# Attention matmuls of an audio tower: per-sequence products on the two diagonal 64x64 quarters of the array

## The diff under test

Each per-sequence product becomes two matmuls, one per half of the batch, with 64 rows of contraction (45 for the transposes and weighted values) and 64 columns of the array: half 0 on rows and columns 0 to 63, half 1 on rows and columns 64 to 127. Outputs keep the layout of the chunk, half above half. Keys, queries and scores then stay plain 128x360 tiles, so `diag` and `twice` and their zeros go away, `pT` has half the size, and each evacuation is one 128x360 instruction: of k on VectorE alone (before half on ScalarE), of the transposes on ScalarE alone (before two of 45x180 on each engine), of the Sin of q one for two, of the second attention's scores one for two. GpSimd's product into `twice` and three of its memsets are left out. The transposes are now products with the identity, two tiles of PSUM become one.

```diff
-    readers = {"k": 2}
...
-        after = drains[b] + readers.get(tile[0], 1)
+        after = drains[b] + 1
...
-                                   ("k", 4, 5), ("s", 5, 7), ("v", 5, 5), ("pta", 7, 5), ("ptb", 7, 5),
-                                   ("pv", 8, 10)):
+                                   ("k", 4, 5), ("s", 5, 7), ("v", 5, 5), ("pt", 7, 5), ("pv", 8, 10)):
...
-        diag = sb("diag", CHUNKS, CB, HALVES, TOK)
-        v = sb("v", CHUNKS, CJ, HALVES, D)
+        k = sb("k", CHUNKS, HALVES, CW)
+        v = sb("v", CHUNKS, CB, D)
...
-        pT = sb("pT", CHUNKS, CB, 2, TOK)
+        pT = sb("pT", CHUNKS, HALVES, CW)
...
+        keys = [slice(D * h, D * h + TOK) for h in range(HALVES)]
...
             def values(t, x, weight):
...
                 for b in range(CB):
-                    j, s = b // 2, b % 2
-                    last = mm(bank[plan[t][0]][half[s], j * P:j * P + P], x[:, c, b * TOK:b * TOK + D],
-                              weight, start=True, stop=True)
+                    for h in range(HALVES):
+                        last = mm(bank[plan[t][0]][half[h], b * D:(b + 1) * D], x[half[h], c, b * TOK:b * TOK + D],
+                                  weight[half[h], half[h]], start=True, stop=True)
...
-            def products(t, stationary, diagonal):
+            def products(t, stationary, moving):
...
                 for b in range(CB):
-                    j, s = b // 2, b % 2
-                    last = mm(bank[plan[t][0]][half[s], 2 * j * TOK:2 * (j + 1) * TOK],
-                              stationary[:, c, b * TOK:b * TOK + D], diagonal[:, c, b, :, :], start=True, stop=True)
+                    for h in range(HALVES):
+                        last = mm(ps(t, half[h])[:, b * TOK:(b + 1) * TOK], stationary[half[h], c, b * TOK:b * TOK + D],
+                                  moving[half[h], c, b * TOK:(b + 1) * TOK], start=True, stop=True)
...
-            def weighted_values(t, pairs):
+            def weighted_values(t):
...
-                for j in range(CJ):
+                for b in range(CB):
                     for h in range(HALVES):
-                        last = mm(bank[plan[t][0]][half[h], 2 * j * TOK:2 * (j + 1) * TOK],
-                                  v[:, c, j, h, :], pairs[:, c, HALVES * j + h, :, :], start=True, stop=True)
+                        last = mm(ps(t, half[h])[:, b * TOK:(b + 1) * TOK], v[keys[h], c, b, :],
+                                  pT[keys[h], c, 0, b * TOK:(b + 1) * TOK], start=True, stop=True)
...
                 if live(s - 7):
                     c = s - 7
-                    for i in range(2):
-                        pe.wait_ge(p_ready[i], c + 1)
-                    for j, n in enumerate(("pta", "ptb")):
-                        claim(pe, (n, c))
-                        for i in range(4):
-                            g = 4 * j + i
-
-                            last = nc.tensor.transpose(bank[plan[(n, c)][0]][:, i * P:i * P + P],
-                                                       twice[:, c, g].rearrange("p i m -> p (i m)"), w("ident"))
-                        last.then_inc(full((n, c)), 1)
+                    t = ("pt", c)
+                    pe.wait_ge(p_ready, c + 1)
+                    claim(pe, t)
+                    for b in range(CB):
+                        for h in range(HALVES):
+                            last = mm(ps(t, half[h])[:, b * TOK:(b + 1) * TOK], e[keys[h], c, b * TOK:b * TOK + D],
+                                      w("ident", D * h, TOK, keys[h]), start=True, stop=True)
+                    last.then_inc(full(t), 1)
...
# ScalarE
-                    act.wait_ge(constants, CONSTANTS)
-                    arrived(act, ("k", c))
-                    f(diag[half[1], c, :, 1, :], ps(("k", c), half[1]).rearrange("p (b t) -> p b t", t=TOK),
-                      ACT.Identity, bias=w("bk", rows=half[1])).then_inc(free(("k", c)), 1)
...
-                    arrived(act, ("pta", c))
-                    for r in range(2):
-                        rows = slice(D * r, D * r + TOK)
-                        last = f(pT[rows, c, 0:4, r, :],
-                                 bank[plan[("pta", c)][0]][rows, :].rearrange("p (g s n) -> p g s n", s=2, n=D)[:, :, r, 0:TOK],
-                                 ACT.Copy)
-                    last.then_inc(free(("pta", c)), 1)
+                    arrived(act, ("pt", c))
+                    f(pT[:, c, 0, :], ps(("pt", c)), ACT.Copy).then_inc(free(("pt", c)), 1)
...
-                for h in range(HALVES):
-                    last = f(diag[half[h], c, :, h, :], qf[half[h], c, 0:CW].rearrange("p (b t) -> p b t", t=TOK),
-                             ACT.Sin, bias=w("sbias", rows=half[h]), scale=PI)
-                last.then_inc(qf_ready, 1)
+                f(qf[:, c, 0:CW], qf[:, c, 0:CW], ACT.Sin, bias=w("sbias"), scale=PI).then_inc(qf_ready, 1)
...
# GpSimd
-            pool.memset(twice[:, :, :, :, TOK:D].rearrange("p c g i m -> p (c g i) m"), 0.0).then_inc(constants, 1)
-            for t in (diag, pT):
-                pool.memset(t[:, :, :, :, :], 0.0).then_inc(constants, 1)
...
-            for c in each:
-                pool.wait_ge(inv_ready, c + 1)
-                pool.tensor_tensor(twice[:, c, :, 1, 0:TOK], e[:, c, 0:CW].rearrange("p (g m) -> p g m", m=TOK),
-                                   rinv[:, c, :].rearrange("p (g o) -> p g o", o=1).broadcast_to([P, CB, TOK]),
-                                   ALU.mult).then_inc(p_ready[1], 1)
...
# VectorE
-                    ts(diag[half[0], c, :, 0, :], ps(("k", c), half[0]).rearrange("p (b t) -> p b t", t=TOK),
-                       w("bk", rows=half[0]), None, ALU.add).then_inc(free(("k", c)), 1)
+                    ts(k[:, c, 0, :], ps(("k", c)), w("bk"), None, ALU.add).then_inc(free(("k", c)), 1)
...
-                    tt(twice[:, c, :, 0, 0:TOK], ec, across(rinv[:, c, :], TOK), ALU.mult).then_inc(p_ready[0], 1)
-                if live(s - 7):
-                    c = s - 7
-                    arrived(dve, ("ptb", c))
-                    for r in range(2):
-                        rows = slice(D * r, D * r + TOK)
-                        last = nc.vector.tensor_copy(
-                            pT[rows, c, 4:8, r, :],
-                            bank[plan[("ptb", c)][0]][rows, :].rearrange("p (g s n) -> p g s n", s=2, n=D)[:, :, r, 0:TOK])
-                    last.then_inc(free(("ptb", c)), 1)
+                    tt(ec, ec, across(rinv[:, c, :], TOK), ALU.mult).then_inc(p_ready, 1)
...
                     arrived(dve, t)
-                    for r in range(2):
-                        rows = slice(D * r, D * r + TOK)
-                        last = tt(pT[rows, s, :, r, :], ps(t, rows).rearrange("p (g n) -> p g n", n=TOK),
-                                  w("causal", rows=rows).rearrange("p (o n) -> p o n", o=1).broadcast_to([TOK, CB, TOK]),
-                                  ALU.mult)
-                    last.then_inc(free(t), 1)
+                    tt(pT[:, s, 0, :].rearrange("p (b n) -> p b n", n=TOK), ps(t).rearrange("p (b n) -> p b n", n=TOK),
+                       w("causal").rearrange("p (o n) -> p o n", o=1).broadcast_to([P, CB, TOK]),
+                       ALU.mult).then_inc(free(t), 1)
```

More of the change, by code:

```diff
@@ L233, in audio_tower_kernel @@
         hh, hlo = xs[:, 0, 0], xs[:, 0, 1]
-        twice = hid[:, :, :, :].rearrange("p u i n -> p (u i n)")[:, 0:CHUNKS * CB * 2 * D].rearrange(
-            "p (c g i m) -> p c g i m", c=CHUNKS, g=CB, i=2)
         k1, kf, q1, qf = x1, x1, e, e
@@ L240, in audio_tower_kernel @@
         h3, x4, s1, s2, gT, res = h1, x1, z, (h0, h01), xs[:, 1, 0], h2
-        ge = pT[:, :, :, :, :].rearrange("p c b h t -> p (c b h t)").rearrange("p (u i n) -> p u i n", u=2, i=4)
-        e2 = diag[:, :, :, :, :].rearrange("p c b h t -> p (c b h t)").rearrange("p (u i n) -> p u i n", u=2, i=4)
+        ge = pT[:, :, :, :].rearrange("p (u c) i n -> p u (c i) n", u=2)
+        e2 = k[:, :, :, :].rearrange("p (u c) i n -> p u (c i) n", u=2)
         def w(name, lo=0, n=None, rows=slice(0, P)):
@@ L251, in audio_tower_kernel @@
         out_stored = sem("out_stored")
-        CONSTANTS = 9
+        CONSTANTS = 6
         constants = sem("constants")
@@ L260, in audio_tower_kernel @@
         inv_ready = sem("inv_ready")
-        p_ready = [sem(f"p{i}_ready") for i in range(2)]
+        p_ready = sem("p_ready")
         stats_ready, bn_step, bn_rstd, y_ready = (sem(n) for n in ("stats_ready", "bn_step", "bn_rstd", "y_ready"))
@@ L430, in _ @@
                     evacuated(pe, ("k", c))
-                    products(("s", c), q, diag)
+                    products(("s", c), q, k[:, :, 0, :])
                     evacuated(pe, "fold")
-                    values(("v", c), x1, Wvl[:, :])
+                    values(("v", c), x1, Wvl)
                 if live(s - 7):
                     c = s - 7
-                    for i in range(2):
```

(33 more changed lines are left out.)

## What the kernel has to compute

```python
# layer 0 attention (B=64, n=m=45, d=64), on the layernorm of h
q = x @ Wq + bq
k = x @ Wk + bk
v = x @ Wv + bv
score = jnp.einsum('bnd,bmd->bnm', q, k) / 64
score = jax.nn.softmax(score, axis=2)
attn = jnp.einsum('bnm,bmd->bnd', score, v)
h = attn @ Wl + bl                      # then a batch norm over all tokens, relu, + x
...
# layer 1 attention: phases of keys and queries, a causal sum in time
key_phase = tanh(tanh(x @ kw1.T + kb1) @ kw2.T + kb2) * PI      # 32 features
query_phase = tanh(tanh(x @ qw1.T + qb1) @ qw2.T + qb2) * PI
value = x @ vw.T + vb
mem_real = jnp.cumsum(cos(key_phase)[..., None] * value[:, :, None, :], axis=1)
mem_imag = jnp.cumsum(sin(key_phase)[..., None] * value[:, :, None, :], axis=1)
retrieved = jnp.sum(mem_real * cos_q + mem_imag * sin_q, axis=2)
return retrieved / sqrt(positions * 32)
```

## Baseline

| what | value |
|---|---|
| time, median of 3 runs | 163.48 us (163.37 to 164.03) |
| the profiled execution's own time | 163.45 us, span 161.4 us |
| granted TensorE clock | 1.00 |
| TensorE busy (matmul / weight load) | 149.7 us, 93% / 97.8 us |
| VectorE, ScalarE, GpSimd busy | 89.5, 104.6, 35.9 us |
| chain that ended last | PE 66%, ACT 13%, DVE 12% |
| first attention, from scores to weighted values | about 21 to 42 us |
| second attention, the same | about 97 to 109 us |

### Profiler output for the unedited kernel

The page is one execution under the profiler, slowest core; times in us unless marked ns, Lnnn a source line. Parts: engine busy times, 40 slices in busy tenths (PEclk is TensorE's granted clock), DMA queues, the critical chain, the costliest instruction groups (busy, mean ns, idle before and its releaser), DMA issues.

```text
span 161.4 us, 2944 instructions
## 1 busy us (share of the span) xinstructions
PE 149.7 (93%) x1092; PEld 97.8 (61%) x1092; DVE 89.5 (55%) x228; ACT 104.6 (65%) x215; POOL 35.9 (22%) x46
## 2 busy tenths in 40 slices
PE   7999899986998699999999899899899999999992
PEld 7635476775644496658555568765568847466440
DVE  0023654998685988315123179853299754656441
ACT  3066997564569786346249999968979853636250
POOL 8900231446902592202020000002420000000000
PEclk9999999999999999999999999999999999999999
DMA  5993000000001775000000000000663001001011
GB/s 141 447 418 142 0 4 0 0 4 2 2 0 36 184 202 135 0 0 0 0 0 4 0 0 0 4 0 6 140 148 80 0 4 46 0 5 45 0 46 46
DMA packets 4669, 9.24 MB, mean 57 GB/s; under 512 B 688, under 2 KB 3888, under 8 KB 4528
## 3 DMA queue, kind: packets, MB, share of 16 engines
q1 hardware_dynamic: 4512, 8.68, 17.3%
q10 hardware_dynamic: 144, 0.38, 0.7%
HBM read 4.64 MB, written 0.74 MB: 33 GB/s over the span
## 4 chain that ended last, share of the span: by engine, by line
PE 66%; ACT 13%; DVE 12%; issue 4%; SPq 2%; DMA 1%; DVEq 0%
PE bank L625 7%; PE bank L532 6%; ACT lnv L658 5%; ACT rstd L662 4%; PE bank L602 4%; PE bank L354 3%; PE bank L603 3%; PE bank L382 3%; PE bank L642 3%; PE bank L592 3%; PE bank L556 3%; PE bank L498 3%; PE bank L389 3%; PE bank L632 3%; PE bank L408 2%
## 5 line engine op out<-in xcount | busy, mean ns | idle before, releaser
L909 DVE TENSOR_TENSOR x<-bank,rstd 128x360 f32<-128x360 f32 x16 | 8.5, 532 | 16.5 <-ACT rstd L662 16.5
L858 POOL TENSOR_TENSOR q<-x,e 128x360 fp32r<-128x360 f32 x8 | 7.6, 960 | 40.3 <-ACT e L667 40.3
L354 PE MATMUL bank<-sq,W 128*128 128x360 f32 x40 | 15.9, 484 | 0.0
L652 ACT ACTIVATE sq<-bank 128x360 f32<-128x360 f32 x16 | 7.5, 467 | 10.3 <-PE bank L348 8.2
L816 ACT ACTIVATE hid<-bank,W 128x360 f32<-128x360 f32 x18 | 9.4, 575 | 7.2 <-PE bank L603 6.9
L827 ACT ACTIVATE diag<-bank,W 128x360 f32<-128x360 f32 x16 | 9.0, 562 | 7.5 <-PE bank L625 4.4
L658 ACT ACTIVATE lnv<-bank,eps 128x360 f32<-128x360 f32 x20 | 11.2, 559 | 2.4 <-PE bank L354 1.6
L1222 DVE TENSOR_TENSOR pT<-bank,diag 128x360 f32<-128x360 f32 x16 | 7.8, 528 | 7.3 <-PE bank L632 7.3
L498 PE MATMUL bank<-xs,w1s 128*128 128x360 f32 x32 | 10.4, 346 | 1.4 <-DMA xs<-q 1.2
L625 PE MATMUL bank<-hid,W 128*64 128x360 f32 x64 | 11.4, 477 | 0.0
L602 PE MATMUL bank<-xs,e1s 128*128 128x360 f32 x32 | 11.1, 348 | 0.0
(11 more groups left out here) (188 smaller groups left out, 334.9 us busy)
## 6 DMA issues: line engine op xcount, KB each, us to landing
W<-wpack SPq DMA_DIRECT2D x1, 2474.0 KB, 11.3
xs<-e SPq DMA_DIRECT2D x8, 180.0 KB, 3.0
xs<-q SPq DMA_DIRECT2D x16, 90.0 KB, 2.3
X<-xblk SPq DMA_DIRECT2D x3, 368.0 KB, 5.6
xs<-e SPq DMA_DIRECT2D x8, 90.0 KB, 2.2
out<-X SPq DMA_DIRECT2D x4, 180.0 KB, 1.9
W<-wpack SPq DMA_DIRECT2D x1, 451.0 KB, 5.2
X<-xblk ACTq DMA_DIRECT2D x1, 368.0 KB, 4.0
```

The costliest lines, as they stand in the source:

```text
L354: mm(ps(t), w("mean"), sq[:, c, :], start=True, stop=True).then_inc(full(t), 1)
```

## Forecast, written ahead of the run

It took TensorE, nearly unbroken in both attentions, as the bound, though VectorE closes the first's chain up to 36.27 us; +4.4 (second) and +2.3 (first) make +6.7, less 1.3: 168.9 us, 8 times in 10 between 160.5 and 172.5.

## On the chip

The edit hardly moved the run time (+0.41%).

The changed kernel takes 164.12 us where the kernel before took 163.39 us in the same comparison: ratio 1.0041, 95% interval 1.0025 to 1.0058. It is slower by about 0.7 us, an eighth of what was forecast. Times are medians of all executions of a kernel; ratios leave out its slow ones, more than 1.5% above its fastest.

The account below looks back on a forecast made before the run.

Parts of the forecast that it names:

- a record of few columns costs 38 ns: Both attentions: short records cost about 38 ns, so 32 records take 1.2 us, 0.55 us more for each of 16 groups.
- values and transposes: Values groups go from 0.92 to 1.2 us, 0.3 us more, eight times; a group of transposes from 1.06 to 1.2 us.
- the way to the other side: Rival: tiles with own rows run side by side, 20 ns a record, only relief left: 160.7 us; chance of faster 0.30.
- the relief of the other engines: First attention: VectorE's copy and slack return about 1.5 us, GpSimd's wait and shorter copies 1.5; second: gaps of 0.86 close.
- the sum: Second attention +4.4 us, first +2.3, in all +6.7, less 1.3 for waits that longer groups fill: 168.9 us.
- The 1.3 us taken off for waits that longer groups would fill: Both attentions together: 1.3 us subtracted from the +6.7 us, as longer groups fill waits.

## Review

### Why the prediction was wrong

It said 168.9 us, +5.5 us; the change cost 0.7 us. The direction was right, the size wrong by a factor of eight, and the main step behind it, the price of a short matmul, was misread.

**The main cause.** The change doubles the matmul records of scores, values and weighted values and keeps their columns (a group of transposes goes from 8 records of 128 columns to 32 of 45). In the second attention, where TensorE is the bound, this costs 1.3 us: eight groups of scores and weighted values take 7.69 us in the chain instead of 5.70, the three later groups of values 2.94 instead of 2.77, and two gaps of 0.86 us close, 1.99 + 0.17 - 0.86 = 1.30. The trace has +1.31 us, and the kernel with only this attention changed was 0.74% slower (0.47 to 1.02). In the first attention the relief of the other engines pays for more than the longer groups: with only this attention changed the kernel was 0.60% faster (0.38 to 0.81), 1.0 us, of which its trace shows 0.45. The two nearly cancel. With only the records of scores and weighted values doubled, on all 128 rows and with nothing taken off the other engines, the kernel took 2.6 us more than before (ratio 1.0157). The whole change cost 0.7 us, so the relief is worth about 1.9 us, an estimate from the two times.

**Step: "a record of few columns costs 38 ns".** Wrong, and the largest miss. It came from a group of 12 records of 8 columns that takes 0.45 us. That group stands behind a 128x128 matmul, and 0.13 us of it are the switch: a group of 32 records takes 1.06 us there and 0.93 us behind a group of its own kind. 0.45 - 0.13 = 0.32 us is 27 ns a record, an estimate, as no group of 8 columns stands behind its own kind. The kernel before already showed the switch: 16 records of 90 columns took 0.77 us in the chain behind a 128x128 matmul and 0.62 us behind their own kind. So 32 records take 0.93 us, 29 ns each, and not 1.2 us: a group of scores or weighted values costs 0.31 us more than 0.62, not 0.55. With sixteen groups this alone makes about 4 us of the forecast.

The Trainium skill, "TensorEngine Tiling (Array Packing)", section "Instruction Overhead", puts about 60 cycles on each matmul and warns against taking a tile from a dimension that is already small. At the full clock that would be 25 ns, an estimate from that page. Taken for each record, of which an fp32 matmul has two, the traces agree: 29 ns for 45 columns, and the estimated 27 ns for 8.

**Step: values and transposes.** Expected 0.3 us more for a group of values and 0.14 us more for one of transposes. A group of values went from 0.92 to 0.98 us in the second attention: 16 records of 128 columns took 58 ns each, and 32 of 64 columns take 31 ns, hardly more than the shortest. A group of transposes that begins without a wait went from 0.99 us to 0.92 (the 1.06 us of the prediction stood behind a wait, and behind one the new group takes 1.13). Both misses are the same 38 ns.

**Step: the way to the other side.** The prediction's rival was that the 38 ns come of two column halves sharing all rows, so that quarters with rows of their own run side by side at 20 ns a record, and only the relief of the other engines is left. Wrong as a mechanism. With the same records of 45 columns on all 128 rows and alternating column halves, groups of 32 took 0.93 us as well, and the kernel was 1.57% slower than before (1.23 to 1.92). Rows of their own bought nothing. What a short matmul needs is a neighbour on another tile of columns: with the eight matmuls of one quarter issued before those of the other, groups took 1.46 us at full clock, 46 ns a record. The Trainium skill, "TensorE: Matmul & The Clock Gate", section "The mechanism" of part 3, says that a weight load overlaps matmuls in flight only when the row group differs, and names beside it a background weight buffer that a load may also go to. By the first the records on all rows should have been the slower ones; they took 0.93 us like the others, and the measurement decides. Whether it is the buffer that makes it so no run here shows.

**Step: the relief of the other engines.** The mechanism was right for GpSimd's product. Before, the transposes waited for GpSimd's 1.14 us product behind the reciprocal, and TensorE stood still for 1.14, 0.57 and 0.22 us near the end of the first attention. After the change it hardly stands still. With a product of that size put back, the end of the first attention moved back by 0.66 us and the kernel to 1.07% above the one before (0.64 to 1.50), from 0.41%. In the second attention the gaps of 0.60 and 0.26 us closed as forecast, but not by one Sin of q instead of two alone: with both Sins kept and only the records doubled, 0.31 us of the 0.86 was left. What VectorE's relief alone is worth stays open: with half of the rows of each copy given back to VectorE as well, 0.28 us were lost up to the last two weighted groups, and then a fall of the clock hid the rest.

**Step: the sum.** For the second attention the prediction added 4.4 us. With 0.31 us more for each of eight groups, 0.17 for the values and the gaps of 0.86 us off, it becomes +1.8 us. Nearly all of the other 0.5 us is a term that it left out: the two groups right behind the gaps took 0.84 us before, 0.22 more than behind their own kind, and lost that with the gaps. That makes the +1.3 us that came. For the first attention it added 2.3 us, and a gain came. The 1.3 us taken off for waits that longer groups would fill was a right kind of term, counted twice: with only the records doubled, TensorE's pauses shrank from 0.86 to 0.31 us in the second attention and from 1.93 to 0.43 us near the end of the first, but the prediction had given these same waits back already, as relief.

**A trap in the two traces.** The changed kernel's first attention ends 1.06 us earlier than that of the kernel before, but 0.62 us of it are there at the first matmul on the input, at 5.62 us against 6.24. The same early start (5.52 us) belongs to the kernel with GpSimd's product put back, which was 1.07% slower than the one before, and two other variants of the changed kernel start at 6.29 us. Stages are compared from their own starts.

### What to carry to other kernels

The price of a short matmul is read from a long run of them, never from a short group behind another tile shape: the start of such a group carries 0.13 us of its own. Cutting a product into smaller tiles with the same streamed columns paid nothing on TensorE here, where a record was near its floor of 29 ns; what it can pay for is in the layout, when zero-padded copies, double evacuations and a slow engine's product go away. Where TensorE closes the chain, count records; where it waits for others, count what they no longer do.

### What the runs showed of the hardware

- A record of 45 fp32 columns costs 29 ns when successive matmuls alternate between two column halves, on 128 rows, 64 rows or 45 rows alike; 90 columns cost 39 ns (0.62 us for 16), 46 ns is the price of 45 columns without alternation.
- Behind a matmul of another tile shape a group takes 0.13 us more (1.06 against 0.93 us). The Trainium skill, "TensorEngine Tiling (Array Packing)", section "Key Properties", says that a change of tiling mode drains TensorE, and the rows agree.
- With a granted clock of 1.00 in both, 16 records of 360 columns took 2.64 us in one execution and 4.48 us in another (of the kernel with only the first attention changed), some 6 us after the start.
- The granted clock fell from 1.00 to 0.50 in the middle of unbroken work: with one quarter after the other at 44 us, after stretches in which TensorE was busy for 2.00 of 2.00 us. It also fell with the product and the copies put back (0.61 on average between 42 and 50 us, after 5.22 of 6.00 us busy), and in two of six executions with the product alone (mean 0.967 and 0.968 over the execution), but not in the changed kernel's profile at the same place. What asks for it stays open.
